# Moving the product with the values between the two bursts of scores in undivided key tiles

## The edit

In tiles that aren't halved, the product moves from behind the second burst to behind the first. The jobs of both steps of such a tile stand behind the second burst; until now the jobs of the first step stood between the two bursts. Halved tiles stay as they are. In the last batch the tail of the first half has its jobs at the places that so far only the second half's tail had. The four filler matmuls of step 2 in the very first unit are gone (steps 0 and 1 keep theirs).

```diff
-def tail_jobs(half):
+def tail_jobs(half, spaced):
...
-            (3, 7 if half else 13): [("stats2", half)], (3, 13 if half else 15): [("store_out", half)]}
+            (3, 13 if spaced else 7): [("stats2", half)], (3, 15 if spaced else 13): [("store_out", half)]}
...
-    for n, at in enumerate((2, 4, 6, 12) if half == 0 else (2, 4, 6, 8)):
+    for n, at in enumerate((2, 4, 6, 12 if spaced else 8)):
...
-    for t, at in enumerate((0, 2, 4, 6) if half else (0, 2, 4, 12)):
+    for t, at in enumerate((0, 2, 4, 12 if spaced else 6)):
...
-            if not tail_before and u == 0 and s < 3:
+            if not tail_before and u == 0 and s < 2:
                 jobs.append(("warm", KEEPING_WARM))
...
             if tail_before:
-                jobs += tail_jobs(1).get((u, s), [])
-            jobs += tail_jobs(0).get((u - GROUPS, s), [])
+                jobs += tail_jobs(1, False).get((u, s), [])
+            jobs += tail_jobs(0, project_next).get((u - GROUPS, s), [])
...
             halved = product and c in HALVED[u]
-            pv = product if part else None
+            between = product and not halved
+            if between:
+                jobs, moved = ([], jobs) if part == 0 else (moved + jobs, [])
+            pv = product if part == (0 if between else 1) else None
             pv_first = product if halved and not part else None
```

## What the kernel has to compute

```python
scores = (einsum('bhqd,bhkd->bhqk', q, k) + einsum('bhqc,bhkc->bhqk', q_stp, cross_kv)) * temp
attn = softmax(scores, axis=-1)
out = einsum('bhqk,bhkd->bhqd', attn, v)
x = layernorm(x + out @ Wo.T + bo)
x = layernorm(x + (relu(x @ W1 + b1) @ W2 + b2))     # 128 -> 512 -> 128
```

## The kernel as it stood

| | |
|---|---|
| median of three runs | 803.02 us (801.66 to 803.23) |
| profiled execution | 801.87 us, its span 800.1 us |
| TensorE matmul busy | 756.6 us, 95% |
| VectorE busy | 654.8 us, 82% |
| ScalarE busy | 645.7 us, 81% |
| GpSimd busy | 216.2 us, 27% |
| 512 row-maximum reductions | 606.5 us, 1218 ns each |
| 1024 exponentials | 551.5 us, 597 ns each |
| granted TensorE clock, mean | 0.973 of full speed |

### Its profile

One profiled execution on the slowest core, in us unless ns is written; L12 is line 12 of the kernel. 1 busy time (PEld: TensorE's weight loads), 2 busy tenths in 40 slices (PEclk: granted clock), 3 DMA queues, 4 the chain that ended last, 5 costly groups with the idle time before them and its releaser, 6 DMA issues. The chain is left out here.

```text
span 800.1 us, 16612 instructions
## 1 busy us (share of the span) xinstructions
PE 756.6 (95%) x5789; PEld 234.3 (29%) x5789; DVE 654.8 (82%) x706; ACT 645.7 (81%) x1265; POOL 216.2 (27%) x340
## 2 busy tenths in 40 slices
PE   8299999999999999999999999999999999999995
PEld 4012222332232223333232223333232223222334
DVE  7588899889888888889898988889898988899113
ACT  4005998899988998889988998889988888888962
POOL 3100031154022331354023341354023311213122
PEclk9559999999999999999999999999999999999998
DMA  3760000024334000124434000124434000100010
GB/s 115 157 153 27 3 3 4 17 48 98 69 81 99 3 2 4 29 45 88 84 73 106 2 3 3 30 43 90 80 64 94 4 1 3 31 3 3 3 28 14
DMA packets 28707, 36.13 MB, mean 45 GB/s; under 512 B 7952, under 2 KB 16912, under 8 KB 28624
## 3 DMA queue, kind: packets, MB, share of 16 engines
q1 hardware_dynamic: 28624, 35.08, 19.9%
HBM read 18.94 MB, written 16.12 MB: 44 GB/s over the span
## 5 line engine op out<-in xcount | busy, mean ns | idle before, releaser
L938 DVE TENSOR_REDUCE neg_max<-row_bank 128x1 f32<-128x1024 f32 x512 | 606.5, 1218 | 94.5 <-PE row_bank L482 90.2
L794 ACT ACTIVATE probs<-score_bank 128x512 f32<-128x512 f32 x1024 | 551.5, 597 | 71.1 <-issue 52.2
L482 PE MATMUL row_bank<-k_op,q_op 51*128 51x512 bf16 x1024 | 318.9, 391 | 22.7 <-DMA k_op<-stacked_kb 13.4
L465 PE MATMUL score_bank<-q_op,k_op 54*128 54x512 bf16 x1024 | 311.2, 382 | 5.5 <-ACT probs L794 4.4
L500 PE MATMUL pv_bank<-probs,v_cur 128*32 128x256 f32 (+1 forms) x2776 | 292.2, 493 | 1.0
L465 PEld LDWEIGHTS score_bank<-q_op,k_op 54*128 54x128 bf16 x1024 | 64.6, 93 | 286.4 <-ACT probs L794 250.6
L500 PEld LDWEIGHTS pv_bank<-probs,v_cur 128*32 128x32 f32 x2776 | 54.7, 108 | 133.7 <-issue 85.6
L1008 POOL CAST max_parts<-neg_max 128x16 bf16<-128x16 f32 x32 | 6.3, 198 | 271.3 <-DVE neg_max L938 271.3
L482 PEld LDWEIGHTS row_bank<-k_op,q_op 51*128 51x128 bf16 x1024 | 62.4, 94 | 51.0 <-DVE neg_max L938 35.4
L1049 POOL TENSOR_TENSOR pre_ln<-y_raw,x_b 128x128 f32<-128x128 f32 x28 | 12.9, 462 | 123.2 <-ACT y_raw L774 123.2
L743 ACT ACTIVATE max_row<-pv_bank 128x128 bf16<-128x128 f32 x32 | 9.1, 283 | 36.8 <-PE pv_bank L560 36.8
(11 more groups left out here) (132 smaller groups left out, 445.6 us busy)
## 6 DMA issues: line engine op xcount, KB each, us to landing
q_op<-stacked_q SPq DMA_DIRECT2D x32, 192.0 KB
k_op<-stacked_k SPq DMA_DIRECT2D x32, 192.0 KB
stacked_q<-q_parts SPq DMA_DIRECT2D x16, 192.0 KB, 2.3
stacked_k<-k_parts SPq DMA_DIRECT2D x16, 192.0 KB, 2.9
xT<-x_t SPq DMA_DIRECT2D x4, 512.0 KB, 4.3
stacked_q<-q_parts SPq DMA_DIRECT2D x16, 128.0 KB, 2.7
stacked_k<-k_parts SPq DMA_DIRECT2D x16, 128.0 KB, 2.8
resid_in<-x SPq DMA_DIRECT2D x8, 256.0 KB, 3.1
```

What stands on the lines that cost most here:

```text
L465: nc.tensor.matmul(bank[:], k_op[rows, 2 * g + pair, c * P:(c + 1) * P], q_op[rows, 2 * g + pair, qh * HALF:(qh + 1) * HALF], start=True, ...
L482: mm = nc.tensor.matmul(half_of(bank, kh), q_op[r:r + KB, 2 * g + pair, q0:q0 + P], half_of(k_op[r:r + KB, 2 * g + pair], kh), start=True, ...
L794: nc.scalar.activation(probs[:, c % PROBS_RING, hh, :], bank[:], ACT.Exp).then_inc(S["score_read"], 1)
L938: nc.vector.tensor_reduce(neg_max[:, unit % 2, hh, t:t + 1], bank[:], AX_X, ALU.max, negate=True).then_inc(S["row_read"], 1)
```

## Expected

TensorE was taken to bound the middle batches (187.7 of 190 us busy), the first being closer to a balance. Losses of 2.4 and 1.5 us less 0.9 us for fillers made about +3 us, near 805.5 us, between 798 and 811.

## On the chip

The edit cost 2.0% of the run time.

The changed kernel takes 818.16 us (817.94 to 820.34, four runs) against 803.02 us, a ratio of 1.0198 with a 95% interval of 1.0178 to 1.0219. It is slower by 2%, 12.7 us above the forecast of 805.5 us. TensorE's clock is no reason for it: the mean granted clock of the profiled executions was 0.977 after and 0.973 before.

The account below looks back on a forecast made before the run.

Parts of the forecast that it names:

- Tiles with a job count zero: Undivided tiles with a job, nearly all in the middle batches: job (1.12 us) and product (1.07 us) swap, costing zero.
- A tile without a job costs 0.05 us: Where maxima run, ScalarE starves about 0.3 us, but VectorE's two reductions want 2.46 of 2.47 us: about 0.05 us lost.
- 48 and five: Jobless tiles: some 48 at about 0.05 us (2.4 us), about five without maxima at the end at 0.3 us (1.5 us).
- The fillers give 0.9 us: Four filler matmuls taken away, under 1 us: a gain of 0.9 us in the sum.
- The other side: First and last batch: evenly spaced scores save 0.1 us in each of 48 tiles, plus fillers: 797.5 us; chance of faster 0.3.

## Afterwards

### Why the prediction was wrong

The forecast was 805.5 us (798 to 811), slower by 0.3%; it is 818.2 us, slower by 2.0%. The direction held, the size did not.

**The main cause.** With the product between the two bursts of scores, TensorE reaches it before what it needs from ScalarE is done, and the jobs behind the second burst reach the other engines later. Two parts of this were measured, 8 and 9 us.

First, the product needs the last exponential of the tile before. Making the changed kernel's products two tiles behind the scores, so that they need older exponentials, took it from 1.0198 to 1.0099 of the kernel before, while the same in the kernel before did nothing (1.0006). That is 8 us.

Second, with tile 6 also in the old order the kernel fell to 0.9984, another 9 us. In that tile the product shares its PSUM bank with the turned row maxima, and the new order puts it where ScalarE is just copying them out: 27 such waits left TensorE idle for 3.2 us. And the jobs that the new order moves back in tile 6 make VectorE late at the end of a batch, so that TensorE waited 0.97 us for it at the start of the fourth batch instead of 0.23; with about 0.75 us at each of three starts that is some 2 us. The rest of the 9 us has no wait of its own named here, and no run separates the copy from the moved jobs.

Together the two parts make about 17 of the 19 us that the changed kernel loses apart from its tail; the earlier tail of the last batch, alone, gives 4 us back (0.9959).

The Trainium skill, PSUM — Partial Sum Buffer, Terms, states that TensorE writing to a bank and quadrant of partitions while ScalarE reads or writes the same one is an error. The trace agrees in so far as the program keeps them apart, with the product starting at 306.98 us, behind the copy's end at 306.83; no run here shows a collision.

**"Tiles with a job count zero."** The prediction put the new order at no cost where an undivided tile has a side job, as a job lasts as long as a product. This step failed, and was the largest miss: the order in them costs 1.4%, 11 us, by the kernel that has the new order only in tiles without a job (1.0057 against 1.0198). The reasoning, that a job (1.12 us) and a product (1.07 us) may swap, holds for a tile in the middle of a row of such tiles: 3.16 us before and after, and 86 of the 128 tiles of the middle batches are unchanged. It left out that a job and a product wait for different things, and that others wait for a job. Tile 6 must wait for the copy (3.11 to 3.35 us in one unit). At the start of a batch VectorE is late by the moved jobs (2.57 to 3.32 us for the first tile). And in the first two tiles of a unit ScalarE also saves the unit's output, 0.60 us; in the new order the save stands in front of the exponential that has to give back the bank of the second tile's first score. That score started 0.74 us behind the start of the job in front of it, and 0.59 us with products two tiles behind, where the save comes a tile later (the pair of tiles went from 6.06 to 6.24 us, and back to 6.06). I looked at the durations and not at the waits.

**"A tile without a job costs 0.05 us."** The prediction had the product wait for the last exponential, ScalarE with two scores left starve, and VectorE's own work hide nearly all of it. The wait and the starving were right. The term was mis-sized: 0.17 us (2.44 to 2.61). I put the starving at 0.31 us and the tile at 2.47; it is 0.54 and 2.61. I had 1.00 us of product and 0.39 us of score against 1.08 us of exponentials. The hand-overs belong in the sum: 0.06 us from the exponential to the product, and 0.48 instead of 0.39 us from the score's start to its exponential, 1.53 us in all. VectorE's two reductions were the floor of the old order, at 2.44 us a tile; at 2.61 us the new one is longer than they are, so they hide nothing of the difference. The count was off too: by the step list there are 34 such tiles, where I had 48 and five, and 34 times 0.17 is 5.8 us. Used only in tiles without a job, with the fillers gone, the order cost 0.98%, 8 us, where I had 3.0 us (2.4 + 1.5 - 0.9); so the tiles around them lose as well, and the traces show it in the third tile of a middle batch (3.31 to 3.84 us), which has a job and the old order there. Its sum, 803.0 + 3.0, is 806.0 and not 805.5 us, which changes nothing.

**"The fillers give 0.9 us."** The tile that the four filler matmuls were in went from 3.96 to 2.87 us, 1.1 us. Its order changed too, so how much of this is the fillers is not shown.

**The tail.** The forecast gave no term to it. The last batch's earlier tail, alone, took the kernel to 798.5 us. Its 4 us gain is larger than the whole loss that I had forecast, and hid part of the miss. It was to be seen in the chain of waits of the kernel before: GpSimd's last norm of the first half, 2.36 us of its end on the chain, then 3.00 us of the residual's load.

**The other side** that I named, more even spacing of the scores with 797.5 us, did not come: with products two tiles behind and tile 6 in the old order, the new order is still not faster than the tail change alone (0.9984 against 0.9959).

### What to carry to other kernels

Before an operation changes its place, list what each operation at both places waits for and who waits for it, not only how long it takes: two operations of equal length are not exchangeable if one of them needs a result that another engine is only just making, or if another engine is waiting for the one that moves back. A consumer placed early wants an older operand; moving the product two tiles behind is the cheap test, and it cost nothing in the old order. And time a diff's parts alone when it has several: here 4 us of gain lay beside 19 us of loss.

### What was not expected of the hardware

A stall can cost twice, by the clock. In the profiled execution of the changed kernel the start of the third batch has windows (columns as above):

```profile
426.00:429.50 3.50, 2.00 (x20) 0.36 (x12) 2.73 (x3) 1.97 (x4) 3.06 (x5) 1.00 0.64 130
429.50:433.50 4.00, 4.00 (x22) 0.69 (x20) 3.04 (x3) 2.58 (x5) 1.33 (x2) 0.57 0.41 103
433.50:460.00 26.50, 25.87 (x204) 7.61 (x205) 22.10 (x20) 23.01 (x47) 3.88 (x7) 1.00 0.24 58
```

TensorE was busy 2.00 of 3.5 us at the full 2.4 GHz, and in the next 4 us the granted clock was 0.57 in the mean, most of the time at its lower level of 1.2 GHz; a product took 1.86 us there instead of 1.06. Most of the gap was TensorE's wait for VectorE at the start of a batch, described above. The first two tiles of that batch lost 1.69 us against 0.82 in the batch before, which has the same wait and kept its clock. The same happened in the first unit of the kernel with tile 6 in the old order, with 0.63 from 67 to 80 us, where the kernel before had 0.87 and the changed kernel 1.00. So the stretches with gaps differ by a few microseconds from one execution to the next, and a single profile doesn't rank kernels that are 3 us apart.
